# Decoder layer on one core: VectorE's scale chains in the narrow cross attention and the routing dealt out one operation at a time

**Trace summary.** One profiled execution on the slowest core, in us unless ns is written; L12 is line 12 of the kernel. 1 busy time (PEld: TensorE's weight loads), 2 busy tenths in 40 slices (PEclk: granted clock), 3 DMA queues, 4 the chain that ended last, 5 costly groups with the idle time before them and its releaser, 6 DMA issues. The chain is left out here.

```text
span 692.9 us, 14259 instructions
## 1 busy us (share of the span) xinstructions
PE 630.6 (91%) x4394; PEld 454.8 (66%) x4394; DVE 461.1 (67%) x1263; ACT 439.7 (63%) x1471; POOL 227.8 (33%) x394
## 2 busy tenths in 40 slices
PE   3799999889899999999868899987789989999998
PEld 1567767666466666767755678865457646776688
DVE  3778888978566666779988898887588821122133
ACT  1679999874556566579646889977367764323400
POOL 2325555410122221325665777763023200000000
PEclk9989999999999999999989999999699999999999
DMA  5500000002364845542100000000200000101002
GB/s 150 155 1 2 2 1 2 1 3 49 87 157 102 204 98 134 134 99 63 51 0 1 2 1 2 2 2 2 91 1 1 2 15 31 31 30 48 27 0 61
DMA packets 56240, 32.06 MB, mean 46 GB/s; under 512 B 2290, under 2 KB 54507, under 8 KB 56171
## 3 DMA queue, kind: packets, MB, share of 16 engines
q1 hardware_dynamic: 55451, 30.69, 17.4%
q10 hardware_dynamic: 720, 0.52, 0.2%
HBM read 20.07 MB, written 11.14 MB: 45 GB/s over the span
## 5 line engine op out<-in xcount | busy, mean ns | idle before, releaser
L1572 POOL TENSOR_TENSOR wide_prob<-wide_prob,wide_rec 128x385 f32<-128x385 f32 (+1 forms) x48 | 42.4, 884 | 127.3 <-DVE wide_rec L1369 127.3
L854 ACT ACTIVATE self_prob<-self_pS,self_mx 128x128 f32<-128x128 f32 x256 | 73.7, 385 | 13.8 <-DVE self_mx L760 12.1
L2173 DVE TENSOR_TENSOR eo<-ex_pE,b 64x512 f32 (+1 forms) x32 | 22.0, 689 | 90.3 <-PE ex_pE L2140 90.1
L2156 ACT ACTIVATE ex_hT<-ex_pH,ex_b 128x512 f32<-128x512 f32 x64 | 42.0, 687 | 57.9 <-DVE ex_b L2166 41.4
L577 ACT ACTIVATE cross_prob<-bank,cross_mx 128x77 f32<-128x77 f32 x256 | 64.2, 372 | 10.8 <-DVE cross_mx L512 10.8
L1629 ACT ACTIVATE wide_prob<-bank,wide_mx 128x77 f32<-128x77 f32 x256 | 60.9, 354 | 15.3 <-DVE wide_mx L1362 15.3
L2140 PEld LDWEIGHTS ex_pE<-w,ex_hT 128*128 128x128 f32 x512 | 58.3, 192 | 3.3 <-issue 3.3
L2140 PE MATMUL ex_pE<-w,ex_hT 128*128 128x128 f32 x512 | 58.3, 275 | 0.0
L2129 PE MATMUL ex_pH<-slotsT,w 128*128 (+1 forms) x128 | 56.2, 593 | 1.1 <-DVE slotsT L2029 1.1
L760 DVE TENSOR_REDUCE self_mx<-self_pS 128x4 f32<-128x512 f32 x64 | 43.7, 685 | 19.5 <-PE self_pS L663 19.4
L519 DVE SCALAR_TENSOR_TENSOR cross_p<-bank,cross_p 77x512 f16<-77x512 f32 x64 | 43.7, 684 | 14.7 <-ACT cross_p L584 14.6
(11 more groups left out here) (251 smaller groups left out, 1568.5 us busy)
## 6 DMA issues: line engine op xcount, KB each, us to landing
wide_mixed<-wide_mixed_hbm SPq DMA_DIRECT2D x16, 576.0 KB, 4.4
wide_mixed_hbm<-wide_made SPq DMA_DIRECT2D x10, 512.0 KB
w<-in_L_ffn_w_dram SPq DMA_DIRECT2D x16, 256.0 KB, 2.9
wide_mixed_hbm<-wide_made SPq DMA_DIRECT2D x6, 384.0 KB
x<-in_x_dram SPq DMA_DIRECT2D x4, 256.0 KB, 3.3
out_dram<-cb_res SPq DMA_DIRECT2D x4, 256.0 KB, 2.3
wide_mixed_hbm<-wide_made SPq DMA_DIRECT2D x6, 128.0 KB
wide_mixed_hbm<-wide_made SPq DMA_DIRECT2D x7, 104.0 KB
```

The lines of the kernel that those rows point to most:

```text
L854: ins = act.activation(prob[:, g, i, :], SC(v)[:, i, :], ACT.Exp, bias=mx[:, g, i:i + 1])
```

**Old kernel.**

| what | value |
| --- | --- |
| time, median of 3 runs | 696.31 us (694.25 to 698.48) |
| profiled execution, its own time | 694.74 us |
| its span in the profile | 692.9 us |
| granted TensorE clock, mean share of full speed | 0.978 |
| busy: TensorE matmuls | 630.6 us (91%) |
| busy: VectorE | 461.1 us (67%) |
| busy: ScalarE | 439.7 us (63%) |
| busy: GpSimd | 227.8 us (33%) |

**Computes.**

```python
x = x + L1_xattn(layernorm(x), context)          # narrow cross attention, 16 heads, 77 keys
xn = rmsnorm(layernorm-ed x, gamma)              # reference: x + L1_ffn(layernorm(x)), which begins with an rmsnorm
logits = einsum('bnd,esd->bnes', xn, sn)         # 8 experts x 64 slots
dispatch = softmax(logits, axis=rows); combine = softmax(logits, axis=slots)
slots = einsum('bnd,bnes->besd', xn, dispatch)   # -> experts -> combined with `combine`
```

**Change tried.** The two chains go from `scale_step`, which makes several linked operations in one place, to `scale_op`, which issues one operation and, ahead of it, waits for the one before it in its chain. A new inner function `scale(t, i)` stands at six places in a round of the cross attention and at four in a round of the routing; each call issues at most one operation. The operations and their operands are the same. The 12 operations are dealt over rounds 2 to 4 (before: blocks at the ends of rounds 2 to 5), the routing's first 26 over rounds 12 to 16 (before: 13 to 16), its second 26 over routing rounds 1 to 7 (before: 1 to 5). The operation with index 0 is itself eight aggregations, one for each batch.

```diff
-SCALE_OPS = 12
+SCALE_OPS, RMS_OPS = 12, 26
 def scale_op(dve, m, stage, first, last, i):
     if i > 0:
         dve.wait_ge(m.s_link, m.link_last[stage, first])
...
     m.link_count[0] += 1
     m.link_last[stage, first] = m.link_count[0]
     ins.then_inc(m.s_link, 1)
 # narrow cross attention, VectorE
+            def scale(t, i):
+                if 2 <= t < 5 and i >= 2:
+                    scale_op(dve, m, "cross", B // 2, B, 4 * (t - 2) + i - 2)
+                    if t == 4 and i == 5:
+                        scale_made(dve, m, "cross", B // 2)
+                if B // 2 + 4 <= t and 6 * (t - B // 2 - 4) + i < RMS_OPS:
+                    scale_op(dve, m, "route", 0, B // 2, 6 * (t - B // 2 - 4) + i)
             for t in range(1, N):
                 v = NG * (t - 1)
+                if t == B // 2 + 4:
+                    stats_done(dve, m, "cross", B // 2)
...
                 top(v)
+                scale(t, 0)
                 rest(v - 3)
+                scale(t, 1)
                 top(v + 1)
                 if valid(t + 1):
                     rows(dve, t + 1)
+                scale(t, 2)
                 rest(v - 2)
+                scale(t, 3)
                 top(v + 2)
                 rest(v - 1)
+                scale(t, 4)
...
-                if 2 <= t < 2 + SCALE_STEPS:
-                    scale_step(dve, m, B // 2, B, t - 2)
-                if B // 2 + 5 <= t < B // 2 + 5 + RMS_STEPS // 2:
-                    if t == B // 2 + 5:
-                        stats_done(dve, m, "cross", B // 2)
-                    for step in range(2):
-                        scale_step(dve, m, 0, B // 2, 2 * (t - B // 2 - 5) + step, rms=True)
+                scale(t, 5)
+            scale_made(dve, m, "route", 0)
 # routing, VectorE
+            def scale(t, i):
+                if 1 <= t and 4 * (t - 1) + i < RMS_OPS:
+                    scale_op(dve, m, "route", B // 2, B, 4 * (t - 1) + i)
             for t in range(N):
+                if t == B // 2:
+                    scale_made(dve, m, "route", B // 2)
...                 # xn of batch t
+                scale(t, 0)
...                 # md (maximum over rows), rd (reciprocal)
+                scale(t, 1)
                 if valid(b):
...                 # mc (maximum over slots)
-                    if t < 6:
-                        for step in range(max(0, 2 * t - 3), min(RMS_STEPS, 2 * t - 1)):
-                            scale_step(dve, m, B // 2, B, step, rms=True)
+                    scale(t, 2)
+                scale(t, 3)
...                 # slotsT and combT of batch t - 3
```

More of the change, by code:

```diff
@@ L187, in stats_done @@
     dve.wait_ge(m.s_stats[stage], n)
-SCALE_OPS = 12
+SCALE_OPS, RMS_OPS = 12, 26
 def scale_op(dve, m, stage, first, last, i):
     cut = slice(first, last)
-    var, veps, rstd, tmp = m.mv[:, cut, 1], m.veps[:, cut], m.rstd[:, cut], m.tmp16[:, cut]
+    var, veps, rstd, tmp, ssq = m.mv[:, cut, 1], m.veps[:, cut], m.rstd[:, cut], m.tmp16[:, cut], m.ssq[:, cut]
     if i > 0:
@@ L206, in scale_op @@
         ins = dve.tensor_scalar(rstd.bitcast(I32), veps.bitcast(I32), -0.5, RSQRT_MAGIC, ALU.mult, ALU.add)
[L207 to L210, removed]
-    else:
-        ins = dve.scalar_tensor_tensor(out=rstd, in0=tmp, scalar=1.5, in1=rstd, op0=ALU.add, op1=ALU.mult)
+    elif i == 12:
+        ins = dve.tensor_tensor(ssq, rstd, rstd, ALU.mult)
+    elif i == 13:
+        ins = dve.tensor_tensor(ssq, ssq, var, ALU.mult)
+    elif i == 14:
+        ins = dve.tensor_scalar(ssq, ssq, float(D), 1e-24, ALU.mult, ALU.max)
+    elif i == 15:
+        ins = dve.tensor_scalar(veps.bitcast(I32), ssq.bitcast(I32), -0.5, RSQRT_MAGIC, ALU.mult, ALU.add)
+    elif i == 25:
+        ins = dve.scalar_tensor_tensor(out=rstd, in0=rstd, scalar=float(D) ** 0.5, in1=veps, op0=ALU.mult, op1=ALU.mult)
+    else:
+        y, v, step = (rstd, veps, i % 3) if i < 12 else (veps, ssq, (i - 16) % 3)
+        if step == 0:
+            ins = dve.tensor_tensor(tmp, y, y, ALU.mult)
+        elif step == 1:
+            ins = dve.scalar_tensor_tensor(out=tmp, in0=tmp, scalar=-0.5, in1=v, op0=ALU.mult, op1=ALU.mult)
+        else:
+            ins = dve.scalar_tensor_tensor(out=y, in0=tmp, scalar=1.5, in1=y, op0=ALU.add, op1=ALU.mult)
     m.link_count[0] += 1
```

**After the run.** New time over old: 0.9886, so faster.

The changed kernel takes 687.28 us (median of 6 runs, 684.27 to 691.73) against 695.09 us for the kernel before, run beside it; the ratio is 0.9886, with a 95% interval of 0.9846 to 0.9925. The forecast was 687.5 us, range 684.5 to 691. The profiled execution took 686.64 us.

A forecast was written before the change was run, and what follows sets the result against it. Nearly full ScalarE, waiting for VectorE once a round, was taken to bound the cross attention, and TensorE the routing. About 10.8 us exposed less 2.2 staying saves 8.6 us: 687.5 us, range 684.5 to 691.

The forecast's parts named there:

- Late cross attention rounds: Cross attention's four rounds with 26 linked operations: 5.30 us over plain rounds exposed, 1.2 us of it staying.
- Early cross attention rounds: Cross attention's 12 earlier operations, at 0.20 us each, hold their rounds for about 2.4 us; 0.5 stays.
- Routing: Three routing rounds with blocks take 2.69 us more, the first block keeps TensorE waiting some 0.4; 0.5 stays.
- Each dealt operation holds VectorE for 0.1 to 0.15 us: Cross attention and routing: without waiting for its predecessor, each takes 0.1 to 0.15 us, so most fit VectorE's idle time.
- The counter-case: If each dealt operation held VectorE's queue 0.20 us on the loop, 64 operations return some 11 us: 697 us, not faster.

**Why the prediction was right, and where a term was off.**

The kernel became faster, 695.09 to 687.28 us, close to the forecast of 687.5. The main cause was right. That the time came so close is in part luck: 8.6 us were to be saved from the 696.31 us then measured, and 7.8 were saved from 695.09. In the sum two errors partly cancel, savings that were put 1.0 us too low and a loss of 2.0 us that was left out.

The main cause is as forecast. The row factors' small operations were issued in blocks in which each waited for the one before, and in the cross attention these stood between the last product of a round and the maximum that ScalarE needs to open the next. ScalarE, nearly full in undisturbed rounds, stood still meanwhile. The four rounds with 26 late operations at their ends took 30.98 us, where plain rounds take 6.42 each. Dealt out, these four rounds fell to 25.74 us, and ScalarE's wait for that maximum in them from 5.4 to 1.3 us. Putting 26 operations of the same size that feed nothing at the old places, each with its wait, brought the rounds to 30.99 us, ScalarE's wait to 5.0 and the kernel to 691.40; without the waits the rounds took 27.81 us, ScalarE waited 2.7 and the kernel took 687.41. So of 0.20 us an operation at that place, 0.12 is the wait for the operation before it and 0.08 is VectorE's own time; dealing out takes away both, the first by putting other work into the wait, the second by moving most of the operations to where VectorE idled anyway (0.73 us in a plain round).

The Trainium skill (VectorE: DVE Perf Modes, "The DRAIN you can't avoid") reports eight copies that took as long with a semaphore after each as with one after the last, and says of them: "the semaphore costs nothing extra here". For operations of eight columns these runs show a price, 0.20 us each with a wait after each and 0.08 without the waits, and the measurement decides.

Step by step:

- **Late cross attention rounds: 5.3 us exposed, 1.2 to come back.** About right: 4.3 us saved, not 4.1. Round 12 and the four after it went from 37.40 to 32.99 us. Round 12 pays 0.83 us over a plain one for the eight aggregations and its first operations, the next three rounds about 0.16 each, and a wait for fresh statistics 0.11 ahead of them: some 1.4 us come back. The 5.3 was read a little low. It set the last of the four rounds against a plain one of 6.42 us, and that round took only 6.00 after the change, with two operations in it; by that the blocks had held the rounds for about 5.7 us, the eight aggregations (0.62 us) among them.
- **Early cross attention rounds: 2.4 us exposed, 0.5 to come back.** This term was mis-sized: it took the price of a linked operation alone and left out that the aggregations there also held the round. In a run with only the cross attention dealt out the stage's opening was 1.08 us shorter and the next three rounds 1.42: 2.5 us saved, not 1.9. The block with the aggregations (0.63 us) took 1.24 us for what the sum held to be three operations of 0.20.
- **Routing: 3.1 us exposed, 0.5 to come back.** About right, 2.8 us saved and not 2.6. With the routing alone dealt out the stretch from its first normalisation to its eighth fell from 28.09 to 25.31 us, 2.78 less; from the fifth normalisation on TensorE then sets the pace at 3.77 us a round.
- **Left out of the sum: TensorE's clock.** In the changed kernel's profile the opening of the cross attention had a granted clock of 0.86, and the routing's first 10.7 us one of 0.50 to 0.56. TensorE had been busy 4.90 of 8.33 us in the drain just ahead of the routing, at 0.59. Of four profiled kernels whose cross attention is dealt out, two took 12.17 and 12.18 us for its opening at 0.86, and two 11.10 and 11.13 at 1.00. Of four whose routing is dealt out, two took 26.22 us each to its eighth normalisation, with the clock at 0.56 and 0.62 after the first 6.2 us, and two 25.31 each, with 1.00 after as long. By these the clock cost the changed kernel's profile 2.0 us, 1.07 and 0.91. At full clock the three savings are 2.5, 4.3 and 2.8, in all 9.6 us where 8.6 was forecast; less the 2.0 that is 7.6. The changed kernel's profile shows 7.5 in these stretches (and 0.6 ahead of them, which the change doesn't explain), and the medians show 7.8. The gain itself is not the clock's: at a mean granted clock of 0.975 four runs of the kernel before took 695.7 to 696.3 us, and two of the changed one 686.6 and 687.9. Whether the change makes the low clock at these two places likelier stays open.
- **Each dealt operation holds VectorE for 0.1 to 0.15 us.** Too simple. From one start to the next it was 0.07 us at the end of a round and from 0.07 to 0.60 elsewhere. The sum over a round happened to fit: six operations filled 0.73 us of idle time and made the round 0.16 longer, 0.9 in all.
- **The counter-case, 0.20 us everywhere and 697 us,** is ruled out: a round with six dealt operations takes 6.58 us against 6.42. Its sum was also short: 64 operations of 0.20 us are 12.8 us and not some 11, which would have made 698.

**What to carry to other kernels.**

In this kernel a chain of small dependent operations cost more in waits than in work: 0.12 of 0.20 us each. Where such a chain stands between one engine's work and the operation that another engine waits for, deal it out one operation at a time between independent work, with few at the place that opens the next round. Find that place by the wait of the fullest engine, and price the chain by rounds with and without it, at the same granted clock.

**What was not expected of the hardware.**

A dealt operation of eight columns, recorded at about 0.15 us in half of its places in the late rounds, is recorded at 0.68 us just behind the normalisation (at 452.35 and 458.93 in the changed kernel's profile), and the next operation starts 0.60 us later; the normalisation itself lets go after 0.31 us there, against 0.60 in plain rounds. GpSimd's mask products run at that time, back to back: this row of its timeline covers the first of the two, 452.35 to 453.03 on VectorE.

```profile
451.65 2.01 POOL L429 TENSOR_TENSOR cross_kmask<-ck,headmask_s 128x308 f32<-128x308 f32 x3
```

If the three products in 2.01 us are equally long, one of them ends at about 452.99, within 0.05 us of VectorE's operation. The normalisation is not needed for it: in the round from 463.21, which has none, an operation takes 0.66 us from 466.20, and of the four products in 2.69 us from 464.15 the third ends, by the same estimate, at 466.17 and the fourth at 466.84. That VectorE waited for GpSimd is argued from these coincidences; no run separates it.

TensorE's clock was at one of two levels: eight routing matmuls took 2.07 us in the changed kernel's profile at a granted clock near 0.5 (1.2 GHz) and 1.16 us in the run with the routing alone dealt out, at 1.00 (2.4 GHz).

```profile
489.93 2.07 PE L2007 MATMUL rt_pLT<-rt_xnT,snT 128*128 128x128 f32 x8 [0.57 <-ACT rt_xnT L2097]
```
```profile
495.56 1.16 PE L1996 MATMUL rt_pLT<-rt_xnT,snT 128*128 128x128 f32 x8 [0.60 <-ACT rt_xnT L2086]
```
